# Paired score products, two buffers of exponentials and a share of the combination for GpSimd in a differential attention

**Trace summary.** How to read it: one execution, slowest core, us unless ns; L and a number is a source line. 1 busy time by engine, 2 the same in 40 slices (tenths; PEclk the granted TensorE clock), 3 DMA queues, 4 the chain that set the end, 5 groups by cost and what they waited for, 6 DMA issues and landing times.

```text
span 3474.5 us, 128704 instructions
## 1 busy us (share of the span) xinstructions
PE 3125.6 (90%) x56318; PEld 2253.0 (65%) x56318; DVE 1726.5 (50%) x6442; ACT 1010.0 (29%) x4545; POOL 594.8 (17%) x2299
## 2 busy tenths in 40 slices
PE   8999999999999999999999998997997997489990
PEld 6777777777777777777777554454454454367770
DVE  4565556556555655655566336146155154632225
ACT  2232223223222322322233233133142152024430
POOL 1121112112122211211122100000000000045550
PEclk9999999999999999999999979979988978699995
DMA  5101010010101001010100000000000000078887
GB/s 207 39 21 41 24 41 21 24 41 21 41 24 40 21 28 36 21 41 24 41 21 28 22 0 1 31 1 1 30 1 19 12 1 7 13 254 315 308 279 293
DMA packets 52516, 211.04 MB, mean 61 GB/s; under 512 B 7026, under 2 KB 9106, under 8 KB 49042
## 3 DMA queue, kind: packets, MB, share of 16 engines
q1 hardware_dynamic: 36242, 157.04, 12.5%
q0 software_dynamic: 13440, 41.98, 3.5%
q10 hardware_dynamic: 2304, 4.20, 0.3%
HBM read 146.56 MB, written 56.62 MB: 58 GB/s over the span
## 4 chain that ended last, share of the span: by engine, by line
PE 82%; DMA 6%; DVE 6%; issue 4%; ACT 1%; POOL 1%; SPq 1%; POOLq 0%; ACTq 0%; DVEq 0%
PE bank L485 41%; PE bank L568 8%; PE bank L491 7%; PE bank L581 7%; PE bank L692 3%; DMA arena<-x_blocks_dram 2%; PE bank L515 2%; PE bank L604 2%; PE bank L705 2%; DMA y_d<-arena 1%; PE bank L582 1%; PE bank L699 1%; PE bank L592 1%; PE bank L632 1%; DVE arena L1024 1%
## 5 line engine op out<-in xcount | busy, mean ns | idle before, releaser
L485 PE MATMUL bank<-arena 128*4 128x128 f32 x49152 | 1521.7, 275 | 18.7 <-DVE arena L930 11.7
L485 PEld LDWEIGHTS bank<-arena 128*4 128x4 f32 x49152 | 1225.3, 88 | 288.7 <-DVE arena L930 130.1
L919 DVE STREAM_TRANSPOSE arena<-bank 128x128 f32<-128x128 f32 x512 | 163.4, 319 | 491.0 <-PE bank L485 491.0
L739 ACT ACTIVATE arena<-arena 128x16 f32<-128x16 f32 x512 | 116.0, 227 | 868.1 <-DVE arena L923 868.1
L491 PE MATMUL bank<-arena 128*128 128x128 f32 x1536 | 276.3, 306 | 87.3 <-DMA arena<-x_blocks_dram 79.0
L491 PEld LDWEIGHTS bank<-arena 128*128 128x128 f32 x1536 | 205.9, 196 | 168.4 <-issue 84.9
L722 ACT ACTIVATE arena<-bank 128x512 f32<-128x512 f32 (+5 forms) x457 | 194.1, 430 | 301.8 <-PE bank L632 115.3
L568 PE MATMUL bank<-arena 128*128 128x512 f32 x640 | 275.7, 593 | 1.9 <-POOL arena L404 1.6
L581 PE MATMUL bank<-arena 64*128 64x256 f32 (+3 forms) x512 | 249.4, 575 | 3.7 <-DVE arena L956 3.5
L400 POOL TENSOR_TENSOR arena<-arena 128x8 f32<-128x8 f32 x512 | 107.4, 210 | 772.7 <-DVE arena L925 772.7
L568 PEld LDWEIGHTS bank<-arena 128*128 128x128 f32 x640 | 121.3, 190 | 154.0 <-issue 153.1
(11 more groups left out here) (196 smaller groups left out, 3652.2 us busy)
## 6 DMA issues: line engine op xcount, KB each, us to landing
arena<-comb_d SPq DMA_DIRECT2D x96, 640.0 KB, 6.4
arena<-experts_dram SPq DMA_DIRECT2D x32, 800.0 KB, 6.4
comb_d<-arena SPq DMA_DIRECT2D x32, 640.0 KB, 3.7
arena<-y_d SPq DMA_DIRECT2D x16, 1024.0 KB, 7.8
arena<-attn_w_dram SPq DMA_DIRECT2D x1, 6144.0 KB, 32.7
arena<-x_blocks_dram SPq DMA_DIRECT2D x16, 256.0 KB, 6.3
arena<-x_columns_dram SPq DMA_DIRECT2D x4, 1024.0 KB, 5.7
shx_d<-arena POOLq DMA_DIRECT2D x4, 1024.0 KB, 4.8
```

Source lines behind the costliest of these rows:

```text
L485: last = mmul(group(n, j), h[:, u % 2, k // 2, :, 1].rearrange("p (b q) -> p b q", q=2)[:, :, k % 2], grouped(whh[:, k, n * D:(n + 1) * D] ...
L739: av(sig1[:, :, 2], pre1, ACT.Sigmoid).then_inc(A_in, 1)
L919: v.transpose(turned1[:].rearrange("p f b q -> p f q b"), in_chunks(K[0])).then_inc(turned_1, 1)
```

**Timings so far.**

- measured time, median of 3: 3478.74 us
- the profiled execution's own time; its span: 3476.28 us; 3474.5 us
- busy: PE, PEld, DVE, ACT, POOL: 3125.6, 2253.0, 1726.5, 1010.0, 594.8 us
- granted TensorE clock, mean: 0.93
- chain that ended last, by engine: PE 82%, DMA 6%, DVE 6%, issue 4%, ACT 1%
- chain, score products L581, masks L582: 7% and 1% of the span
- chain, P·V L604, transposes L592: 2% and 1%
- score products L581: records, mean, busy: 512, 575 ns, 249.4 us

**Task.**

```python
def _L0_attn_ref(x, l_q1, l_k1, l_q2, l_k2, wq, wk, wv, wo):      # x: (4, 512, 512)
    lmbda = jnp.exp(jnp.sum(l_q1 * l_k1)) - jnp.exp(jnp.sum(l_q2 * l_k2)) + L_INIT
    q, k, v = x @ wq.T, x @ wk.T, x @ wv.T
    # q, k: 16 heads of 64; v: 8 heads of 64; S = 512 positions
    scores = jnp.einsum('bhqd,bhkd->bhqk', q, k) / math.sqrt(dh)
    attn = softmax(scores + causal, axis=-1)
    attn = attn[:, :nh] - attn[:, nh:] * lmbda          # P1 - lambda P2, 8 heads
    out = jnp.einsum('bhqk,bhkd->bhqd', attn, v)
    o = out normalised over groups of 8, * (1.0 - L_INIT)
    return o @ wo.T

x = x + _L0_attn_ref(_L0_cond_ref(cond_2048, x, ...), ...)         # GRU over 512 steps, then attention
x = x + _L0_ffn_ref(_L0_cond2_ref(x, cond_2048[:, None, :]), ...)  # causal conv of 4 taps, MoE of 32 experts, top 4
```

**Modification.** The two products of a pair (`hf` 0 and 1 on rows 0 to 63 and 64 to 127 of the array) follow each other, and both masks come behind them. The maximum is taken over both tiles of a pair in one operation. The exponentials alternate between two buffers (`probs`), so that `exps(u)` waits for unit u-2. VectorE combines head 0; GpSimd does head 1 with a multiplication by the row scale and an addition. VectorE's order is changed: the next unit's first maximum comes before `combine(u)`, the second behind it. The P·V product of a head now covers its own 64 columns of V and no longer 128.

```diff
--- before.py
+++ after.py
@@ -142,7 +142,7 @@
         xrT = ca(KD, T)
         yT = ca(KD, T)
         x2T = ca(KD, T + 3)
-        stat = ca(3, 16)
+        stat = ca(4, 16)
         msq = ca(QT, 64)
         rsq = ca(QT, 64)
         nwt = ca(QT, 64)
@@ -153,6 +153,7 @@
         srg, sru, srd, sgl = ck(T), ck(T), ck(T), ck(2, T)
         shx = vv
         oT = Pm
+        probs = (Pm, yT)
 
         cm = Carver(top)
         s_all = cm(MT, E)
@@ -206,7 +207,8 @@
         acc = fx(YB, D)
         fy = Carver(phase0)
         yg = fy(YB, TOPK * D)
-        K = [ctx.enter_context(nc.psum_tensor(f"bank{i}", [P, 512], F32)) for i in range(8)]
+        banks = ctx.enter_context(nc.psum_tensor("banks", [P, 8, 512], F32))
+        K = [banks[:, i, :] for i in range(8)]
 
 
         comb_d = nc.dram_tensor("comb_d", (E, P, EW), F32, kind="Internal").ap()
@@ -234,6 +236,7 @@
         lam_ld, lam_d, lam_a, lam_pe = sem("lambda_loaded"), sem("lambda_dve"), sem("lambda_act"), sem("lambda_pe")
         xr_ld = sem("x_columns_loaded")
         pj_pe, pj_a, pj_d = sem("proj"), sem("proj_copied_act"), sem("proj_copied_dve")
+        Dp_ok, Dq_ok, sc_ok = sem("probs_combined_by_pool"), sem("second_probs_scaled"), sem("row_scales")
         S_ok, nb_ok, ex_ok, D_ok, T_ok, TA_ok, TD_ok, PV_ok, O_ok = (sem(n) for n in (
             "scores", "neg_max", "exps", "probs_combined", "probs_transposed", "pT_act", "pT_dve", "pv", "heads_out"))
         at_dve = sem("attn_dve_chain")
@@ -410,6 +413,14 @@
             steps(NT - 1, lambda u: hs_t[:, NT - 1, :, :, :, u], 1)
 
             for b in range(B):
+                for u in range(NU):
+                    nk = (UNITS[u][0] + 1) * P
+                    pool.wait_ge(sc_ok, b * NU + u + 1)
+                    if u:
+                        pool.wait_ge(T_ok, b * NU + u)
+                    g.tensor_scalar(Dm[:, 1, 0:nk], probs[u % 2][:, 3, 0:nk], stat[:, u % 4, 15:16], None, ALU.mult).then_inc(Dq_ok, 1)
+                    pool.wait_ge(Dq_ok, b * NU + u + 1)
+                    g.tensor_tensor(Dm[:, 1, 0:nk], Dm[:, 1, 0:nk], probs[u % 2][:, 1, 0:nk], ALU.add).then_inc(Dp_ok, 1)
                 pool.wait_ge(sy_a, b * QT + QT)
                 pool.dma_start(shx_d[b].rearrange("i p d -> p i d"), shx[:]).then_inc(sx_out, 16)
 
@@ -573,17 +584,20 @@
                 def scores(u):
                     i, c = UNITS[u]
                     nk = (i + 1) * P
-                    for j in range(4):
-                        w, hf = j // 2, j % 2
-                        r = slice(64 * hf, 64 * hf + 64)
+                    for w in range(2):
                         if u:
-                            pe.wait_ge(ex_ok, (b * NU + u) * 4 - 3 + j)
-                        mmul(K[j][:, 0:nk], qT[r, c + 4 * w, i * P:(i + 1) * P], kT[r, c + 4 * w, 0:nk], start=True, stop=False)
-                        mmul(K[j][:, i * P:nk], identb[:], maskb[:], start=False, stop=True).then_inc(S_ok, 1)
+                            pe.wait_ge(ex_ok, (b * NU + u) * 4 - 2 + 2 * w)
+                        for hf in range(2):
+                            r = slice(64 * hf, 64 * hf + 64)
+                            mmul(K[2 * w + hf][:, 0:nk], qT[r, c + 4 * w, i * P:(i + 1) * P], kT[r, c + 4 * w, 0:nk], start=True, stop=False)
+                        for j in (2 * w, 2 * w + 1):
+                            last = mmul(K[j][:, i * P:nk], identb[:], maskb[:], start=False, stop=True)
+                        last.then_inc(S_ok, 1)
 
                 def turn(u):
                     i, c = UNITS[u]
                     pe.wait_ge(D_ok, b * NU + u + 1)
+                    pe.wait_ge(Dp_ok, b * NU + u + 1)
                     if u:
                         pe.wait_ge(TA_ok, b * NU + u)
                         pe.wait_ge(TD_ok, b * NU + u)
@@ -601,8 +615,8 @@
                     for hf in range(2):
                         for kb in range(i + 1):
 
-                            last = mmul(K[6 + u % 2][:, hf * P:(hf + 1) * P], DT[:, u % 2, hf, kb * P:(kb + 1) * P],
-                                        vv[:, kb, c * P:(c + 1) * P], start=kb == 0, stop=kb == i)
+                            last = mmul(K[6 + u % 2][:, hf * DH:(hf + 1) * DH], DT[:, u % 2, hf, kb * P:(kb + 1) * P],
+                                        vv[:, kb, c * P + hf * DH:c * P + (hf + 1) * DH], start=kb == 0, stop=kb == i)
                     last.then_inc(PV_ok, 1)
 
                 scores(0)
@@ -784,12 +798,13 @@
                 def exps(u):
                     i, c = UNITS[u]
                     nk = (i + 1) * P
-                    if u:
-                        act.wait_ge(D_ok, b * NU + u)
+                    if u > 1:
+                        act.wait_ge(D_ok, b * NU + u - 1)
+                        act.wait_ge(Dp_ok, b * NU + u - 1)
                     for j in range(4):
-                        act.wait_ge(nb_ok, (b * NU + u) * 4 + j + 1)
-                        av(Pm[:, j, 0:nk], K[j][:, 0:nk], ACT.Exp, bias=stat[:, u % 3, 4 + j:5 + j],
-                           accum_out=stat[:, u % 3, 8 + j:9 + j]).then_inc(ex_ok, 1)
+                        act.wait_ge(nb_ok, (b * NU + u) * 2 + j // 2 + 1)
+                        av(probs[u % 2][:, j, 0:nk], K[j][:, 0:nk], ACT.Exp, bias=stat[:, u % 4, 4 + j:5 + j],
+                           accum_out=stat[:, u % 4, 8 + j:9 + j]).then_inc(ex_ok, 1)
 
                 def pT(u):
                     i, c = UNITS[u]
@@ -803,8 +818,8 @@
                     act.wait_ge(PV_ok, b * NU + u + 1)
                     for hf in range(2):
                         hd = 2 * c + hf
-                        last = av(osb[:, i, hd * DH:(hd + 1) * DH], K[6 + u % 2][:, hf * (P + DH):hf * (P + DH) + DH], ACT.Copy,
-                                  scale=stat[:, u % 3, 12 + hf:13 + hf])
+                        last = av(osb[:, i, hd * DH:(hd + 1) * DH], K[6 + u % 2][:, hf * DH:(hf + 1) * DH], ACT.Copy,
+                                  scale=stat[:, u % 4, 12 + hf:13 + hf])
                     last.then_inc(O_ok, 1)
 
                 for u in range(NU + 2):
@@ -945,7 +960,7 @@
                 dve.wait_ge(ex_st[u], 16 * NT + 16)
             ch(v.memset(x2T[:, :, 0:3], 0.0))
 
-            NCA = 2 * NU + 9 + KD * 3
+            NCA = NU + 9 + KD * 3
             for b in range(B):
                 lk = Chain(dve, at_dve, b * NCA)
                 for n in range(1, NPJ, 2):
@@ -955,15 +970,14 @@
                         dve.wait_ge(sx_out, b * 16)
                     v.tensor_scalar(d, K[1][:], DH ** -0.5 if n < 8 else 1.0, None, ALU.mult).then_inc(pj_d, 1)
 
-                def neg_max(u):
+                def neg_max(u, w):
                     i, c = UNITS[u]
                     nk = (i + 1) * P
-                    s = stat[:, u % 3, :]
-                    if u >= 3:
-                        dve.wait_ge(O_ok, b * NU + u - 2)
-                    for j in range(4):
-                        dve.wait_ge(S_ok, (b * NU + u) * 4 + j + 1)
-                        v.tensor_reduce(s[:, 4 + j:5 + j], K[j][:, 0:nk], AX.X, ALU.max, negate=True).then_inc(nb_ok, 1)
+                    s = stat[:, u % 4, :]
+                    if u >= 4:
+                        dve.wait_ge(O_ok, b * NU + u - 3)
+                    dve.wait_ge(S_ok, (b * NU + u) * 2 + w + 1)
+                    v.tensor_reduce(s[:, 4 + 2 * w:6 + 2 * w], banks[:, 2 * w:2 * w + 2, 0:nk], AX.X, ALU.max, negate=True).then_inc(nb_ok, 1)
 
                 def pT(u):
                     i, c = UNITS[u]
@@ -976,23 +990,24 @@
 
                     i, c = UNITS[u]
                     nk = (i + 1) * P
-                    s = stat[:, u % 3, :]
+                    s = stat[:, u % 4, :]
                     dve.wait_ge(ex_ok, (b * NU + u) * 4 + 4)
                     lk(v.reciprocal(s[:, 12:16], s[:, 8:12]))
-                    lk(v.scalar_tensor_tensor(s[:, 14:16], s[:, 14:16], lam[:, 40:41], s[:, 8:10], ALU.mult, ALU.mult))
+                    v.scalar_tensor_tensor(s[:, 14:16], s[:, 14:16], lam[:, 40:41], s[:, 8:10], ALU.mult, ALU.mult).then_inc(sc_ok, 1)
+                    dve.wait_ge(sc_ok, b * NU + u + 1)
                     if u:
                         dve.wait_ge(T_ok, b * NU + u)
-                    for hf in range(2):
-                        last = v.scalar_tensor_tensor(Dm[:, hf, 0:nk], Pm[:, 2 + hf, 0:nk], s[:, 14 + hf:15 + hf], Pm[:, hf, 0:nk], ALU.mult, ALU.add)
-                    last.then_inc(D_ok, 1)
-
-                for u in range(NU + 1):
-                    if u < NU:
-                        neg_max(u)
-                    if u:
-                        pT(u - 1)
-                    if u < NU:
-                        combine(u)
+                    v.scalar_tensor_tensor(Dm[:, 0, 0:nk], probs[u % 2][:, 2, 0:nk], s[:, 14:15], probs[u % 2][:, 0, 0:nk], ALU.mult, ALU.add).then_inc(D_ok, 1)
+
+                for w in range(2):
+                    neg_max(0, w)
+                for u in range(NU):
```

(6 more changed lines are left out.)

**After the run.** Change in run time: +3.7%.

The changed kernel takes 3611.06 us (median of four runs, 3606.34 to 3617.87) against 3484.84 us for the kernel before on the same chip: 1.0371 times, 95% interval 1.0348 to 1.0394, so 3.7% or about 126 us slower. Its profiled execution took 3614.24 us, with a span of 3612.5 us.

A forecast was written before the change was run, and what follows sets the result against it. TensorE was taken to bound the attention loop, afterwards a chain through VectorE and GpSimd. About 26 us won over four sequences, less 38 us for block 2 at half clock, gave 3490 us, range 3438 to 3542.

The forecast's parts named there:

- The score pair overlaps in the array: Attention loop, TensorE: two 64-row score products of a pair overlap; a block 3 pair takes about 1.3 us instead of 2.4.
- The P·V products get shorter with half the columns: Attention loop, TensorE: halved P·V width brings turning plus weighing in block 3 to 2.1 us instead of 2.7.
- GpSimd's two operations take 0.7 and 1.2 us in block 3: Combining head 1: 0.7 and 1.2 us, scaled from 1.27 us for 1,024 elements, two operands taken as 1.7 times dearer.
- The chain at full clock comes to 7.4 us: Block 3 unit: first pair, paired maximum, row scales, GpSimd, handoffs, turning and weighing sum to 7.4 us, against 7.5 before.
- the paired maximum: VectorE, next unit's first maximum over both tiles of a pair, ahead of combining: 1.25 us in block 3.
- The clock: Blocks 2 and 3: idle TensorE may lose full clock; half clock in block 2 only costs 38 us, +12 in sum.
- The extreme case: Half clock for all of blocks 2 and 3: costs 38 + 46 us against 26 won, about 3537 us.
- Blocks 0 and 1 give back 8 us per sequence: Attention blocks 0 and 1: about 8 us less per sequence; a block 1 unit 6.2 us against 6.8 to 8.0.
- a sequence's end: End of each sequence: GpSimd lengthens it by 1 to 2 us.

**Why the prediction was wrong.**

The forecast was 3490 us, no clear change, in a range of 3438 to 3542 us. The kernel took 3611 us, 3.7% more than before.

**The main cause is VectorE's new order, which puts the whole combination behind the next unit's first paired maximum, so that GpSimd's two operations stand in a serial chain.** With the combination alone moved ahead of that maximum, the kernel took 3438.6 us in place of 3611.1, which is 1.3% faster than before the change. In the changed order a unit is one chain: score pair, paired maximum, row scales, GpSimd's multiplication, GpSimd's addition, transposes, P·V. TensorE was idle for 134 us ahead of the transposes, and over blocks 2 and 3 (the units with 384 and 512 keys) its granted clock was 0.52 to 0.57, near the 1.2 GHz level, where it was 0.96 to 1.00 before. The prediction wrote this chain down and summed it too short: 7.4 us for a block 3 unit at full clock, which measured 9.0 to 9.5 us. And it put too little weight on the clock staying at half.

Four kernels, all with the other parts of the change, separate the order from GpSimd (the kernel before took 3479 to 3485 us beside them):

| median us | maximum first (changed order) | combination first |
|---|---|---|
| GpSimd combines head 1 | 3611.1 | 3438.6 |
| VectorE combines both heads | 3492.1 | 3401.8 |

The order costs 172 us with GpSimd in the chain and 90 us without. The new order without GpSimd comes out even with the kernel before (1.0024 times), so the order by itself eats what the rest of the change gains, and the 3.7% loss takes both.

Step by step:

- *The score pair overlaps in the array.* Right. At full clock two block 3 pairs start 1.28 us apart, masks included, where two single scores took 2.43 us (2366.91 to 2369.34 in the kernel before); the prediction said 1.3 us. The Trainium skill, TensorE: Matmul & The Clock Gate, Part 3, "The mechanism", states that products on different row groups run at the same time; the trace agrees.
- *The P·V products get shorter with half the columns: transposes and P·V 2.1 us in place of 2.7.* Wrong. At full clock 12 records took 1.43 us (next row's start less own) with 128 columns in the kernel before:

```profile
2365.48 1.50 PE L604 MATMUL bank<-arena 128*128 128x128 f32 x12
2366.91 1.12 PE L581 MATMUL bank<-arena 64*128 64x512 f32 x2
```

  and 1.38 us with 64 columns in the changed order kept at full clock:

```profile
2376.10 1.45 PE L620 MATMUL banks<-arena 128*128 128x64 f32 x12
2377.48 1.13 PE L592 MATMUL banks<-arena 64*128 64x512 f32 x4
```

  Transposes and 16 such records took 2.73 us (2384.21 to 2386.94) against 2.75 (2371.68 to 2374.43). At half clock 8 records took 1.74 us against 1.84. Of this term of 0.6 us per unit 0.02 to 0.1 us came. A likely reason, which no run tested by itself, is the weight load: the weights still have 128 columns and are loaded for each record, and the profile has weight loads running for as long as the products (141.9 and 140.9 us busy in the changed kernel). The Trainium skill, TensorE: Matmul & The Clock Gate, Part 2, "Step-by-step: what each phase is for", states that the load's time goes with its columns; these rows fit that.
- *GpSimd's two operations take 0.7 and 1.2 us in block 3.* The multiplication was mis-sized threefold: it measured 2.12 us for 512 elements, the addition 1.26 us. The first was scaled from a select of 1,024 elements (1.27 us) as if all operations with one tensor operand went at one rate, and the second taken as 1.7 times as dear for its two operands. No row shows that factor; measured, it is the multiplication that is 1.7 times as dear as the addition. That is 1.4 us more in each block 3 unit.
- *The chain at full clock comes to 7.4 us, as long as TensorE's old 7.5.* Wrong by the two terms above, 1.4 and 0.6 us: kept at full clock by spare products on TensorE, the changed order took 9.0 to 9.5 us for such a unit. The terms for the score pair and the paired maximum (1.3 and 1.25 us) were right, at 1.28 and 1.22 us. So the chain is longer than TensorE's old unit at full clock too: with the spare products the kernel took 3516 us against 3484.5 before. With the combination first and one spare product per unit in blocks 2 and 3 in place of three, it took 3415.5 us, and such a unit 5.2 to 6.8 us at the same clock.
- *The clock.* The prediction doubted that the full clock would be kept. The doubt was right and the weight given to it too small. The 3490 us had only block 2 at half clock; both blocks stayed near it: in the sequence looked at the granted clock was 0.50 from 2350 to 2410 us and 0.56 from 2410 to 2440, with TensorE idle for 1.7 to 3.6 us in each unit. The extreme case in the text, half clock in both blocks and 3537 us, still had too short a unit, 8.2 us in block 2 and 10.2 us in block 3; units took 8.2 to 10.2 and 10.9 to 12.9 us. Those two blocks lost 39 us in this sequence, where the extreme case had 21 (84 us over four). Keeping TensorE busy in its idle time brought the clock back to 1.00 and the time down by 95 us, to 3516 us, with no other edit.
- *Blocks 0 and 1 give back 8 us per sequence.* They gave back 3 us in the sequence looked at, with block 1 units of 5.5 to 7.5 us where the sum had 6.2. How the 6.2 us was made up isn't on record; the same two mis-sized terms would lengthen it.
- *The second buffer of exponentials* had no term in the sum. It lets the exponentials go ahead of the combination, but the new order of VectorE doesn't use what that frees: ahead of the maximum in one block 3 unit VectorE idled for 4.30 us while finished exponentials waited for their row scales. No run took the second buffer away alone.

GpSimd is not a cause by itself. The same two operations, put alone into the kernel before, left its time unchanged (1.0005 times, 0.9982 to 1.0027), because they ran under the next unit's four scores. Only the last unit of each sequence had none: there TensorE waited 3.0 us in place of 0.8, 2.2 us more, where the prediction had 1 to 2 us for a sequence's end. In the changed order they stand in the chain, and taking them out of it gave 119 us; with the order mended, 37 us.

**What to carry to other kernels.**

When a change speeds up the engine that sets the time, write down for each engine's program order what its next operation waits for; an operation that is ready, standing behind one that waits for the next round, turns a pipeline into a chain. Then sum that chain with rows of the very form of operation, and once more at half clock, since idle TensorE time can be paid for twice. A gain from narrower products is to be checked first against rows of products with the same weights: here half the columns gave next to nothing (1.38 us in place of 1.43 for 12 records).

**What the runs showed of the hardware.**

- GpSimd multiplies a tile by a per-row scale more slowly than it adds two tiles. The groups by form of the changed kernel (busy us, mean ns):

```profile
L421 POOL TENSOR_SCALAR arena<-arena 128x512 f32<-128x512 f32 x16 | 33.9, 2116 | 115.6 <-DVE arena L996 115.6
...
L423 POOL TENSOR_TENSOR arena<-arena 128x512 f32<-128x512 f32 x16 | 20.2, 1262 | 1.3
...
L421 POOL TENSOR_SCALAR arena<-arena 128x128 f32<-128x128 f32 x16 | 12.1, 756 | 331.0 <-DVE arena L996 331.0
...
L423 POOL TENSOR_TENSOR arena<-arena 128x128 f32<-128x128 f32 x16 | 7.2, 452 | 1.3
```

  From 128 to 512 elements the multiplication grows by 3.5 ns per element, (2116 - 756) / 384, and the addition by 2.1. The Trainium skill, GPSIMD Engine Reference, section 4.1, "Engine selection", states that one-input operations are roughly at line rate and two-input ones about twice as slow as VectorE's. The addition is near that, at 1.7 times VectorE's 0.75 us for its combined multiply and add. The multiplication, with one tile and a scale per row as its inputs, took 2.8 times VectorE's operation, which reads two tiles: that doesn't fit. The measurement decides.
- In the changed order with VectorE combining both heads, full clock was kept in block 3 units of 6.9 to 7.3 us in which TensorE idled for 1.95 us, while the changed kernel, idle for 2.3 to 3.6 us of 10.9 to 12.9, stayed at half clock for most of block 3.
- Spare products on TensorE, whose results nobody reads, made the changed kernel 95 us faster (3611.1 to 3516.0 us). No wait was taken away and only work was added, so the gain is the clock's: granted 1.00 over blocks 2 and 3 in place of 0.52 to 0.57.
- Two products in float32 on rows 0 to 63 and 64 to 127 of the array took 1.28 us as a pair with 512 columns and both masks, where two alone took 2.43 us.
